# The differences of W2's tiles formed by GpSimd instead of the vector engine

### What does this kernel compute?

```python
x = x + _L0_attn_ref(_layernorm(x), Wq, Wk, Wv, Wo, rms_w)
# feed-forward: B, S, D, H = 4, 2048, 2048, 8192
up_gate = einsum('bsd,hd->bsh', layernorm(x), W1)
up_lin = einsum('bsd,hd->bsh', layernorm(x), W3)
hidden = fwht(silu(up_gate) * up_lin)
out = einsum('bsh,dh->bsd', hidden, W2)
x = x + out
```

### What was edited?

The function `combine` of the vector engine now forms the sum alone and counts it with `w2_sums`. GpSimd, after its last weight load, runs a loop of its own over all 128 pairs, forms the difference and counts it with `w2_diffs`. A landing buffer is loaded again when both counts have passed it. TensorE waits for the count of the tile that it takes. Each engine waits only for the place in the ring that it writes itself.

```diff
             elif gi >= 4:
-                e.wait_ge(s("w2_combined"), gi - 3)
+                e.wait_ge(s("w2_sums"), gi - 3)
+                e.wait_ge(s("w2_diffs"), gi - 3)
             e.dma_start(out=w2land[gi % 4][:, :], in_=w2_h.ap()[gi // 32, gi % 32]).then_inc(s(f"w2_landed{gi % 4}"), 16)
...
+        for gi in range(128):
+            mblk, p = gi // 32, gi % 32
+            e.wait_ge(s(f"w2_landed{gi % 4}"), 16 * (gi // 4 + 1))
+            if mblk == 0 and p < W2_EARLY:
+                e.wait_ge(s("gate_mm" if p < 2 else "lin_mm"), 63)
+            elif mblk == 0:
+                e.wait_ge(s("lin_mm"), 64)
+            elif p < W2_RING:
+                e.wait_ge(s("out_tiles"), TILES_UPTO[mblk - 1, 1, p if mblk == 1 else p + 32 - W2_RING])
+            else:
+                e.wait_ge(s("out_tiles"), TILES_UPTO[mblk, 1, p - W2_RING])
+            e.tensor_sub(w2_tile(mblk, 1, p), w2land[gi % 4][:, 0:512], w2land[gi % 4][:, 512:1024]).then_inc(s("w2_diffs"), 1)
...
-            e.wait_ge(s("w2_combined"), 32 * mblk + p + 1)
+            e.wait_ge(s("w2_diffs" if d else "w2_sums"), 32 * mblk + p + 1)
...
-            elif mblk == 0:
-                e.wait_ge(s("out_tiles"), TILES_UPTO[0, 0, p - W2_RING])
             elif p < W2_RING:
-                e.wait_ge(s("out_tiles"), max(TILES_UPTO[mblk - 1, 0, p + 32 - W2_RING],
-                                              TILES_UPTO[mblk - 1, 1, p if mblk == 1 else p + 32 - W2_RING]))
+                e.wait_ge(s("out_tiles"), TILES_UPTO[mblk - 1, 0, p + 32 - W2_RING])
             else:
-                e.wait_ge(s("out_tiles"), TILES_UPTO[mblk, 1, p - W2_RING])
-            wa, wb = w2land[gi % 4][:, 0:512], w2land[gi % 4][:, 512:1024]
-            e.tensor_add(w2_tile(mblk, 0, p), wa, wb)
-            e.tensor_sub(w2_tile(mblk, 1, p), wa, wb).then_inc(s("w2_combined"), 1)
+                e.wait_ge(s("out_tiles"), TILES_UPTO[mblk, 0, p - W2_RING])
+            e.tensor_add(w2_tile(mblk, 0, p), w2land[gi % 4][:, 0:512], w2land[gi % 4][:, 512:1024]).then_inc(s("w2_sums"), 1)
```

### Where does the old version spend its time?

How to read it: one execution, slowest core, us unless ns; L and a number is a source line. 1 busy time by engine, 2 the same in 40 slices (tenths; PEclk the granted TensorE clock), 3 DMA queues, 4 the chain that set the end, 5 groups by cost and what they waited for, 6 DMA issues and landing times.

```text
span 2186.2 us, 28517 instructions; the slowest of 8 cores (2180.0 to 2186.2 us)
## 1 busy us (share of the span) xinstructions
PE 2094.7 (96%) x10525; PEld 993.6 (45%) x10736; DVE 819.0 (37%) x1305; ACT 288.6 (13%) x434; POOL 263.4 (12%) x476
## 2 busy tenths in 40 slices
PE   2789999999999999999999999999999989999999
PEld 0444545445455444444444444444444434444444
DVE  2555334334345441121322124422312592344432
ACT  0223112112022111111111111111111000000000
POOL 0222233233332000000000000000000000000000
PEclk9999999999999999999999999999999999999999
DMA  7535204222743445444444444444444573656572
GB/s 174 136 106 108 49 11 68 49 42 37 125 78 97 136 116 107 77 76 70 76 73 74 77 77 70 76 77 70 76 77 70 151 213 100 211 170 213 164 220 79
DMA packets 62485, 222.67 MB, mean 102 GB/s; under 512 B 7568, under 2 KB 8080, under 8 KB 58256
## 3 DMA queue, kind: packets, MB, share of 16 engines
q0 software_dynamic: 27648, 100.68, 28.3%
q1 hardware_dynamic: 25488, 103.39, 15.0%
q10 hardware_dynamic: 9216, 16.78, 3.0%
HBM read 304.70 MB, written 16.78 MB: 147 GB/s over the span
## 4 chain that ended last, share of the span: by engine, by line
PE 93%; DMA 2%; DVE 2%; issue 2%; ACT 1%; SPq 0%; DVEq 0%; ACTq 0%
PE pP L507 29%; PE pl L698 20%; PE pg L689 20%; PE p L705 19%; DMA H128s<-H 1%; PE pX L516 1%; PE pg L677 1%; PE pg L676 1%; PE pA L574 1%; ACT xlna L760 1%; DMA w2land<-w_t 1%; SPq L380 0%; DVE mom L872 0%; PE pg L653 0%; PE pl L659 0%
## 5 line engine op out<-in xcount | busy, mean ns | idle before, releaser
L689 PE MATMUL pg<-xln,wb 128*128 128x512 bf16 x1976 | 443.0, 379 | 2.1
L698 PE MATMUL pl<-xln,wb 128*128 128x512 bf16 x1976 | 443.0, 379 | 2.1
L705 PE MATMUL p<-wb,hid 128*128 128x512 bf16 x1819 | 404.0, 381 | 11.8 <-DVE xln L1072 5.6
L1083 DVE TENSOR_TENSOR htmp<-gsil,pl 128x1024 bf16<-128x1024 bf16 x64 | 78.2, 1222 | 655.7 <-PE pl L698 643.7
L689 PEld LDWEIGHTS pg<-xln,wb 128*128 128x128 bf16 x2016 | 197.3, 98 | 237.9
L698 PEld LDWEIGHTS pl<-xln,wb 128*128 128x128 bf16 x2016 | 197.3, 98 | 237.8
L705 PEld LDWEIGHTS p<-wb,hid 128*128 128x128 bf16 x1856 | 181.6, 98 | 233.0 <-issue 18.0
L849 ACT ACTIVATE gsil<-pg 128x1024 bf16<-128x1024 f32 x64 | 65.6, 1024 | 771.1 <-PE pg L689 771.1
L1071 DVE TENSOR_TENSOR wb<-w2land 128x512 bf16<-128x512 f32 x128 | 88.6, 692 | 180.8 <-PE p L705 160.3
L1053 DVE TENSOR_TENSOR hid<-hid 128x1024 bf16<-128x1024 bf16 x160 | 110.5, 691 | 9.7 <-ACT hid L841 0.2
L1054 DVE TENSOR_TENSOR hid<-hid 128x1024 bf16<-128x1024 bf16 x160 | 109.9, 687 | 0.0
(11 more groups left out here) (108 smaller groups left out, 1816.0 us busy)
## 6 DMA issues: line engine op xcount, KB each, us to landing
wb<-w_t POOLq DMA_DIRECT2D x128, 512.0 KB, 6.2
w2land<-w_t SPq DMA_DIRECT2D x128, 512.0 KB, 4.2
xland<-xa SPq DMA_DIRECT2D x8, 1024.0 KB, 12.5
xland<-x SPq DMA_DIRECT2D x8, 1024.0 KB, 6.0
xs<-x SPq DMA_DIRECT2D x8, 1024.0 KB, 8.8
xp_s<-xs SPq DMA_DIRECT2D x8, 1024.0 KB, 5.9
xlna<-wo_t POOLq DMA_DIRECT2D x8, 512.0 KB, 17.0
xln<-xp_s ACTq DMA_DIRECT2D x16, 256.0 KB, 16.4
```

What stands on the lines that cost most here:

```text
L689: mm = e.matmul(pg[par][:, HALF[half]], wb1[par][:, k * 128:(k + 1) * 128], xln[:, col(k, half)], start=(k == 0), stop=(k == 15))
L698: mm = e.matmul(pl[par][:, HALF[half]], wb3[par][:, k * 128:(k + 1) * 128], xln[:, col(k, half)], start=(k == 0), stop=(k == 15))
L705: return e.matmul(p8[tc][:, :], hid[:, hs:hs + 128], w2_tile(mblk, d, p), start=(at == 0), stop=(at == 63))
L1083: e.tensor_mul(htmp[par][:, :], gsil[par][:, :], pl[par][:, :]).then_inc(s("gated"), 1)
```

### What were the times without the change?

| what | us |
|---|---|
| time, median of 3 runs | 2186.68 |
| time of the profiled execution | 2187.87 |
| its span, slowest core | 2186.2 |
| TensorE busy | 2094.7 |
| vector engine busy | 819.0 |
| GpSimd busy | 263.4 |
| W2's sums, L1071, x128, busy | 88.6 |
| W2's differences, L1072, x128, busy (71.3 + 16.7) | 88.0 |
| TensorE idle at L705 until a difference tile of W2, 8 times | 5.6 |
| TensorE idle at L705 until a butterfly, once | 4.0 |

### Faster or slower?

About level: a run takes 0.39% more time than it did.

The kernel after takes 2195.48 us (median of 6 runs) where the kernel before takes 2187.14 us (6 runs, same comparison): 1.0039 times as long, 95% interval 1.0024 to 1.0055. It is slower by about 8.3 us; 3.3 us were forecast, and the time lies within the forecast range. In some executions of any kernel here the cores of one die run at a lower clock and the time is several per cent longer; medians include these, ratios leave them out (without them 2195.16 beside 2186.47 us).

A forecast was written before the change was run, and what follows sets the result against it. TensorE bounds the kernel; combines count only where the last product begins. There 5.6 us over some 14 pairs, about 2.2 us of it hidden in load waits, adds 3.4 us: 2190 us, range 2178 to 2201 us.

The forecast's parts named there:

- Where the change acts: Combines count only where the last product begins, about 1740 to 1775 us; later nothing is gained or lost.
- The two engines exclude each other: Vector engine and GpSimd on SBUF operands seem to exclude each other: a GpSimd addition took 0.90 us instead of 0.45.
- The price of a pair: At the last product's start, sum, butterfly and difference take 3 x 0.60 + 1.0 = 2.8 us, 0.4 us more than before.
- The sum of it, 3.4 us: Up to the butterfly the first difference tile needs: 5.6 us over some 14 pairs, about 2.2 us hidden, 3.4 us added.
- 2.2 us hide in waits for loads: Of the 5.6 us added before the butterfly the first difference tile needs, about 2.2 us hides in load waits.
- The clock: Where the last product begins, a longer drop of TensorE's clock adds perhaps one more us.
- The other side: Engines overlap at the last product's start: 1.8 us a pair, most of TensorE's idle time, some 8 us, goes: 2178 us.

### Why was the prediction right?

The main cause of the measured outcome is that a vector instruction which reads two operands from SBUF and a GpSimd subtraction, which reads SBUF too, take turns instead of running at the same time. A subtraction of GpSimd takes 1.07 us from the vector engine, where the subtraction that it replaces took 0.60 us of it. The number that shows it: with GpSimd writing constants in place of the differences, so that it reads nothing, and waits, counts and order the same, the kernel was 6.7 us faster than the kernel before (2182.34 beside 2189.02 us) instead of 8.3 us slower (2195.48 beside 2187.14), and the vector instructions kept 0.69 us; with useless subtractions added beside the kernel before it took 2207.23 us instead of 2189.02, and vector instructions grew from 0.68 to 1.75 us.

- **Where the change acts.** The prediction said that the sums and differences of W2's tiles count only where the last product begins, from about 1740 to 1775 us. Right: with the differences of block 0 alone put back on the vector engine, the time was that of before (2189.73 beside 2189.02 us), and from 1830 to 2150 us TensorE was busy for 320 of 320 us in both kernels.
- **The two engines exclude each other.** This was read from a single row of before, a GpSimd addition of 0.90 us instead of 0.45 that had begun 0.1 us behind the start of a two-operand vector instruction. One row was thin ground for it, and the prediction said only that the two seem to exclude each other. Right, as the two comparisons above show. The Trainium skill, on the page SBUF — State Buffer, section Who interferes with whom, says that a vector instruction with two SBUF inputs contends with a GpSimd instruction that reads SBUF, and not with one that only writes it. The traces agree with both halves: 1.75 us beside subtractions, 0.69 beside constant writes.
- **The price of a pair** (a sum, a difference and the two halves of a butterfly). Forecast 2.8 us instead of 2.4, measured 2.88 with one difference in each pair. The prediction took 1.0 us for a difference, from a GpSimd multiply; a turn of it costs the vector engine 1.07 us.
- **The sum of it, 3.4 us, was too small.** These are the mis-sized terms: TensorE's idle time rose by 6.6 us in the mean of 8 cores, and TensorE is released by the last butterfly that it waits for 8.4 us later. The prediction charged one difference to each of 14 pairs, 14 x 0.4 = 5.6 us. Up to that butterfly, the 16th, there are 15 pairs, but 17 turns of GpSimd (18 on one core): it isn't tied to the butterflies and runs ahead of the vector engine's sums as far as loads have landed. Both start the stretch with 7 pairs done; when the 16th butterfly ends, 22 sums are formed and 25 differences begun (24 on one core). Five differences in a row between 1749.65 and 1758.11 us stretched two pairs of core 5 to 3.96 and 5.01 us. That costs 17 x 1.07 - 15 x 0.60 = 9.2 us. And the prediction let 2.2 us hide in waits for loads, without a row that shows how much of them would vanish. There were about so much of them before, 2.6 us in the mean of 8 cores, but 1.8 us stayed, so only 0.8 us hid. 9.2 - 0.8 = 8.4 us is what the whole stretch shows: 48.4 us instead of 40.0.
- **The clock.** Forecast perhaps one more microsecond through a longer drop; measured 2.3 (5.1 against 2.8 us of clock loss). TensorE's granted clock fell to 0.50 of full speed near the end of waits of 2.1 to 4.4 us, three times on core 5 instead of once: there were more drops, at waits that were longer than thought.
- **Why 2190 was still near.** 3.4 and perhaps 1 us were forecast (the 2190 holds only the first), 6.6 and 2.3 measured, so the slowdown was 2.5 times the forecast one. It looks near because both are small beside 2190 us. The direction and the mechanism held, but the forecast lay 5.5 us too low, and that the range, 2178 to 2201 us, held the time says little: it also held 2178, the forecast for the opposite mechanism.
- **The other side.** Had the engines overlapped, 2178 us was forecast, from a pair of 1.8 us. With GpSimd only writing, the pair did take 1.80 us, and the kernel 2182.34 us. What is left there is 4.0 us of TensorE idle time, 2.8 to 3.1 us of it in one wait for the butterfly that the first difference tile needs, so the chain of sums and butterflies is still a little too long; the forecast had let all but about 1 us of the idle time go.

### What carries over to other kernels?

Moving elementwise work like this, with two SBUF operands, from the vector engine to GpSimd doesn't split it, it lengthens it, wherever the vector engine is busy with two-operand instructions at the same time: the two engines then need the sum of both, and GpSimd's instruction is the longer one (1.07 us of a turn against 0.60). It costs nothing where the vector engine has slack, as in blocks 1 to 3, but there it brings nothing either. Before such a move, look in the trace for a GpSimd instruction that began just behind a vector instruction and compare its duration with that of its like; and what can be tried in its place is work that doesn't read SBUF on one of the two sides. Count the turns, not the pairs: an engine that isn't tied to the other's program runs ahead and puts extra turns into the very stretch that counts.

### What did the runs show of the hardware that was not expected?

- **Turns are not always taken.** A waiting GpSimd subtraction got its turn behind the current vector instruction nearly every time in the kernel after (the longest of its 128 took 1.82 us on any core), but in the experiment with useless subtractions one stayed on record for 46.79 us on core 3, one for 44.00 us on core 6 and one for 4.03 us on core 5, behind a gapless vector engine. What decides between the two isn't settled by these runs. In each of that kernel's other three executions one core, too, ended at 2190 to 2194 us and the rest at 2198 to 2206, but of these there is no trace. The kernel after, whose landing buffers wait for the differences, didn't show it. The Trainium skill, on the page SBUF — State Buffer, section SBUF: two separate sides, says that whichever of the two starts first gets the shared ports for the whole instruction and the other blocks. The 1.75 us agree with it; it says nothing of a wait over more than seventy instructions of the other engine (46.8 us at 0.60 us each, 78), and there the measurement goes further than the page.
- **The wait for a turn is inside the recorded duration,** on both engines. A vector instruction of 1.75 us with no idle time before it looks like a slower instruction. It is told from one by the same line showing 0.68 and 1.75 us and hardly anything in between (on core 5 of after 147 and 35 of 186 instructions past 1725 us).
- **A vector instruction with one operand in PSUM is untouched.** The gating product (L1091, one operand in `pl`, which is PSUM) took 1.22 us from 1727.53 on, the same as everywhere, and the difference that GpSimd began at 1727.50 kept its undisturbed 1.27 us.
- **An unhindered difference is slower than the multiply that priced it.** GpSimd's 128x512 multiply with f32 output took 1.04 us in the attention stage; most of the f32 subtractions with bf16 output took 1.26 to 1.27 us in blocks 1 to 3. The experiments don't say which difference between the two makes it.
